# Decoder layer pair on one core: the opening reordered, five context copies moved to ScalarE, one residual add and its statistics moved to earlier blocks

## What was changed

Less is issued ahead: 32 unused products instead of 48 at the start, and the two runs of 5 and 9 around the first sums are gone. The first chunk's sums stand ahead of the second chunk's scores, piece 7 of the projections goes to another bank, and ScalarE repeats the reciprocals before it keeps piece 7. VectorE computes the third chunk's products behind the first chunk's division. Context lots 5, 7, 8, 11 and 12 are copied out of PSUM by ScalarE. The third group is turned back at block 23 instead of 24, its add is at block 24 and its statistics are at block 25, both instead of 26.

```diff
+        KEPT_BY_SCALAR = (5, 7, 8, 11, 12)
+
+        def wait_lots_kept(eng, last):
+            by_scalar = len([b for b in KEPT_BY_SCALAR if b <= last])
+            eng.wait_ge(s_ctx_kept, last + 1 - by_scalar)
+            if by_scalar:
+                eng.wait_ge(s_ctx_kept2, by_scalar)
...
                 if b >= 1:
-                    pe.wait_ge(s_ctx_kept, b)
+                    wait_lots_kept(pe, b - 1)
...
+        def keep_lot_act(act, b):
+            cols = lot_of(b)[3]
+            act.wait_ge(s_ctx_turned, b + 1)
+            act.activation(CT[:, :, cols], turned_bank(b)[:, :, 0:cols.stop - cols.start], ACT.Copy).then_inc(s_ctx_kept2, 1)
...
-        WARM = 48
+        WARM = 32
...
-        PIECE_BANK = (3, 4, 5, 6, 7, 6, 7, 6, 7)
+        PIECE_BANK = (3, 4, 5, 6, 7, 6, 7, 7, 7)
...
             project(pe, 0)
             project(pe, 1)
-            keep_clock(pe, 0, WARM // 8)
+            keep_clock(pe, 0, 6)
             opening_turn(pe, 1)
             local_scores(pe, 0)
             for n in range(2, 7):
                 project(pe, n)
+            local_sums(pe, 0)
             local_scores(pe, 1)
             project(pe, 7)
-            keep_clock(pe, 0, 5)
-            local_sums(pe, 0)
-            keep_clock(pe, 0, 9)
             local_spread(pe, 0)
...
             keep_piece(act, 6)
+            local_repeat(act, 0)
             keep_piece(act, 7)
+            bias_residual(act, 0)
             round_lots(act, range(0, 1))
-            local_repeat(act, 0)
-            bias_residual(act, 0)
...
             local_products(dve, 1)
-            local_products(dve, 2)
             local_invert(dve, 0)
             local_add_up(dve, 0)
             local_divide(dve, 0)
+            local_products(dve, 2)
             local_shift(dve, 1)
...
-            if t == 24:
+            if t == 23:
                 local_turn_back(pe, 2)
...
+            if TURN_LOT_AT.get(t - 1) in KEPT_BY_SCALAR:
+                keep_lot_act(act, TURN_LOT_AT[t - 1])
...
-            if t - 1 in TURN_LOT_AT:
+            if t - 1 in TURN_LOT_AT and TURN_LOT_AT[t - 1] not in KEPT_BY_SCALAR:
                 keep_lots(dve, [TURN_LOT_AT[t - 1]])
...
-            if t == 26:
+            if t == 24:
                 local_add(dve, 2)
+            if t == 25:
                 early_statistics(dve, 3, 2)
...
-                        pe.wait_ge(s_ctx_kept, CTX_LOTS if j == BLOCKS - 1 else j // 2 + 1)
+                        wait_lots_kept(pe, CTX_LOTS - 1 if j == BLOCKS - 1 else j // 2)
```

More of the change, by code:

```diff
@@ L127, in decoder_kernel @@
         s_normed = sem("norm_applied_by_vector")
-        s_ctx_turned, s_ctx_hi, s_ctx_lo, s_ctx_kept, s_idh = (sem(n) for n in (
-            "context_turned", "context_high", "context_low", "context_kept", "fp16_identity"))
+        s_ctx_turned, s_ctx_hi, s_ctx_lo, s_ctx_kept, s_idh, s_ctx_kept2 = (sem(n) for n in (
+            "context_turned", "context_high", "context_low", "context_kept", "fp16_identity", "context_lot_kept_by_scalar"))
         CN = VN[:, :, 0:P]
```

## What the kernel has to compute

```
x: (1, 1024, 128)   ctx: (1, 6404, 128)      all float32
x = x + local(ln(x))          # ln, q/k/v projections, softmax over 3 neighbours forward and 3 backward,
                              # 16 heads of 8; joined, + residual, ln, gelu(out @ Wo + bo)
x = x + xattn(ctx, ln(x))     # q = comb @ Wq + bq; k, v = ctx @ Wk + bk, ctx @ Wv + bv; softmax(q k^T) v over
                              # all 6404 rows; + residual, ln * gamma + beta
x = x + ffn(ln(x))            # spectral mixing, folded to one 128x128 matrix
x = x + causal_attention(ln(x))
x = x + second_xattn(ln(x), ctx)
x = x + moe(ln(x))            # 8 experts, top 2
```

## Where the time went without the edit

| | |
|---|---|
| time, median of 3 | 667.93 us (667.92 to 668.09) |
| profiled execution | 667.91 us, its span 665.9 us |
| TensorE busy | 623.1 us (94%) |
| VectorE busy | 557.0 us (84%) |
| ScalarE busy | 459.2 us (69%) |
| GpSimd busy | 311.6 us (47%) |
| 44 to 93 us: TensorE, VectorE, ScalarE busy | 42.32, 39.23, 33.42 of 49.00 us |
| granted TensorE clock in both of the stretches 0 to 12 us and 44 to 93 us | 1.00 |

### One profiled run, no edit

How to read it: one execution, slowest core, us unless ns; L and a number is a source line. 1 busy time by engine, 2 the same in 40 slices (tenths; PEclk the granted TensorE clock), 3 DMA queues, 4 the chain that set the end, 5 groups by cost and what they waited for, 6 DMA issues and landing times. The chain is left out here.

```text
span 665.9 us, 14897 instructions
## 1 busy us (share of the span) xinstructions
PE 623.1 (94%) x5771; PEld 468.7 (70%) x5771; DVE 557.0 (84%) x1166; ACT 459.2 (69%) x774; POOL 311.6 (47%) x414
## 2 busy tenths in 40 slices
PE   8998799999998898899999998999999889999993
PEld 6777689999988864233333367799989788677773
DVE  4878799999998758998887458999999993888887
ACT  2675788887877465456667757787878897866661
POOL 1576348575566750222210238297988876010001
PEclk9999999999999999999999999999999999999997
DMA  8200000000008001000000021211010000000001
GB/s 261 93 1 1 2 1 1 2 1 2 1 2 253 2 12 46 9 1 1 1 1 1 1 64 33 64 33 33 1 34 2 1 1 2 1 2 1 2 1 32
DMA packets 11101, 16.84 MB, mean 25 GB/s; under 512 B 1548, under 2 KB 8856, under 8 KB 10776
## 3 DMA queue, kind: packets, MB, share of 16 engines
q1 hardware_dynamic: 10888, 15.89, 8.0%
q10 hardware_dynamic: 144, 0.01, 0.0%
HBM read 10.13 MB, written 0.52 MB: 16 GB/s over the span
## 5 line engine op out<-in xcount | busy, mean ns | idle before, releaser
L1013 ACT ACTIVATE BIG<-BIG,PBIAS 128x512 f32<-128x512 f32 x208 | 143.6, 710 | 39.8 <-DVE BIG L1098 39.4
L1058 DVE TENSOR_TENSOR RM<-PS,RM 128x512 f32<-128x512 f32 x192 | 128.0, 676 | 19.9 <-ACT BIG L1033 16.5
L1033 ACT ACTIVATE BIG<-PS 128x512 f32<-128x512 f32 x208 | 119.8, 580 | 27.9 <-PE PS L948 23.9
L1098 DVE TENSOR_TENSOR BIG<-BIG,PS 128x512 f32<-128x512 f32 x200 | 131.7, 677 | 0.7 <-PE PS L994 0.7
L924 POOL TENSOR_TENSOR BIG<-BIG 128x512 f16<-128x512 f32 x96 | 111.7, 1165 | 11.0 <-ACT BIG L1018 4.0
L946 PE MATMUL PS<-QH,CT 128*128 128x256 f16 (+1 forms) x408 | 111.2, 273 | 3.7 <-DVE RM L1055 2.2
L976 PE MATMUL PS<-VN,BIG 128*128 128x129 f32 x832 | 111.7, 277 | 0.0
L948 PE MATMUL PS<-QH,CT 128*128 128x256 f16 (+1 forms) x408 | 111.2, 273 | 0.0
L947 PE MATMUL PS<-QL,CT 128*128 128x256 f16 (+1 forms) x408 | 111.2, 272 | 0.0
L1719 ACT ACTIVATE BIG<-PS 128x1024 f32<-128x1024 f32 (+3 forms) x96 | 73.7, 811 | 45.4 <-PE PS L1659 45.2
L976 PEld LDWEIGHTS PS<-VN,BIG 128*128 128x128 f32 x832 | 101.0, 191 | 0.9
(11 more groups left out here) (384 smaller groups left out, 1266.4 us busy)
## 6 DMA issues: line engine op xcount, KB each, us to landing
BIG<-BIG SPq DMA_DIRECT2D x2, 2048.0 KB, 8.6
VN<-in_ctx SPq DMA_DIRECT2D x1, 1664.0 KB
VN<-in_ctx SPq DMA_DIRECT2D x1, 1536.0 KB, 10.4
BIG<-in_L_ffn_W SPq DMA_DIRECT2D x6, 256.0 KB, 3.3
XN<-in_L_ffn_W SPq DMA_DIRECT2D x6, 256.0 KB, 2.9
BIG<-BIG SPq DMA_DIRECT2D x32, 32.0 KB, 1.8
XT<-in_L_ffn_W SPq DMA_DIRECT2D x4, 256.0 KB, 3.5
SQUARES<-in_squares SPq DMA_DIRECT2D x1, 960.0 KB, 6.5
```

The costliest lines, as they stand in the source:

```text
L1013: act.activation(slot(b), slot(b), ACT.Exp, bias=PBIAS[0:rows_of(chunk(b)[1]), :]).then_inc(s_pr, 1)
L1033: act.activation(slot(b), score_bank(b), ACT.Copy).then_inc(s_scc, 1)
L1058: dve.tensor_tensor(r, score_bank(b), r, ALU.max).then_inc(s_ring, 1)
L1098: dve.tensor_tensor(s2, s2, m.unsqueeze(1).broadcast_to([P, 2, QW]), ALU.subtract).then_inc(s_sub, 1)
```

## Expected

TensorE hardly idles after the opening and score-only blocks, so any start it gains there should carry to the end: 667.93 - 0.7 (opening) - 0.8 (blocks) = 666.4 us, range 664.8 to 668.0.

## Measured

The kernel now needs 1.0% more time.

The changed kernel took 674.17 us (median of four runs, 671.36 to 679.35) against 667.92 us before (667.36 to 668.09): a ratio of 1.0104 with a 95% interval of 1.0087 to 1.0122. It is 6.25 us slower, where 1.5 us less was forecast, and its own runs spread over 8 us where those of the kernel before spread over 0.7 us (18 later runs of the kernel before spread over 2.1 us). The profiled execution took 673.89 us, its span is 671.9 us.

What follows compares the result with a forecast made beforehand.

Steps and rivals of the forecast that it cites:

- 0.7 us gained in the opening: Opening, to 44 us: net gain of 0.3 to 1.1 us, say 0.7, after giving back time for the third chunk's products.
- 0.8 us in the blocks behind it: Score-only blocks, to 93 us: net gain of 0.4 to 1.5 us, say 0.8, from moved copies, add and statistics.
- 2.5 us gained before that: Opening: first turn 1.5 us sooner with 32 unused products; first division about 1 us nearer still by reordering the first sums.
- its slower case: Third products share VectorE with GpSimd throughout, ScalarE copies delay its other work: 668.5 us; slower by over 0.2% given 0.13.
- The price put on the third products: Opening, VectorE: third chunk's products between first division and second shift, 1.4 to 2.2 us given back.
- The five copies moved to ScalarE: Score-only blocks: about 3 us off VectorE; most of TensorE's 4.0 us copy waits change owner, lot 8 gains most.
- the moved add and statistics: Score-only blocks: moved, not removed; they leave TensorE's 2.2 us wait only as far as VectorE idles in blocks before.

## Looking back

### Why the prediction was wrong

**The main cause.** The changed kernel lost its time by one line: VectorE computes the third chunk's products behind the first chunk's division instead of ahead of its reciprocals. With that line alone put back, and all the rest of the change kept, the kernel took 667.63 us (ratio 1.0001 to the kernel before, interval 0.9990 to 1.0012) against 674.17 us with it (ratio 1.0104, interval 1.0087 to 1.0122). Behind the division the products delay the second chunk's shift from 25.29 to 27.53 us, TensorE idles 2.31 us ahead of the second chunk's sums, and its granted clock is 0.50, that is 1.2 GHz, from 34 to 44 us; with the line put back the idle time is gone and the clock is 1.00 from 24 us to the end of the opening. The first score product comes at 49.60 us instead of 43.35 us. Of these 6.25 us, 2.2 us are the later sums themselves (31.14 against 28.92 us), and the other 4.0 us are the half clock between the sums and the first score.

**The step that failed.** The forecast was 0.7 us gained in the opening, 0.8 us in the blocks behind it, and 666.4 us in all. The prediction read every duration of the opening at full clock. It took the unused products for filler that only stood in the way, saw that the third chunk's products had sat in idle time and would cost 1.4 to 2.2 us behind the division, and set them against 2.5 us gained before that. It never asked what TensorE would do in the meantime, and so put its clock at nothing; nor was the clock in its slower case, which stopped at 668.5 us. The 0.7 us gained came out as 5.28 us lost, about 4 us of it in the half-clock stretch. The Trainium skill, TensorE: Matmul & The Clock Gate, "What's actually happening", says that a gate sets the array's clock by how busy the engine has been recently, with 1.2 GHz as the idle level and 2.4 GHz as the busy one; the trace agrees, with 0.50 and 1.00 and nothing between them but averages over a change, and with products of one shape at 3.43 and 1.89 us.

**What was right in the opening.** The shorter start (32 unused products instead of 48) does start the first turn sooner (7.48 against 9.32 us), and the first division ends 1.0 us sooner, though the forecast was 2.5 us in all: the fall of the clock at 20 us made the second chunk's scores 1.5 us longer, and they stand ahead of the spread that the division waits for. The price put on the third products was about right too: 2.29 us for them, and a shift 1.2 us later than before.

**Which of the removed unused products mattered.** Sixteen fewer at the start, alone in the kernel before, gave 667.65 us (ratio 0.9993, interval 0.9983 to 1.0002), with a clock of 1.00 in the whole opening: harmless, and no gain that can be told from none. The fourteen around the first sums, put back in the changed kernel, held the clock up to 30 us and gave 673.73 us: they prevent the small fall at 20 us and not the large one. So taking unused products away was not the cause of the loss.

**The clock and not only the order.** The direct price is the 4.0 us above, in one pair of traces. The spread of the runs points the same way. The changed kernel with unused products put into both gaps ran six times between 669.56 and 674.80 us, with mean granted clocks from 0.997 down to 0.989; an estimate, 0.008 times a span of 671 us, gives 5.4 us, against 5.2 us between the two times. The changed kernel's runs go from 671.36 us (clock 0.990) to 679.35 us (0.978): 0.012 times 671 is 8.1 us, against 8.0 us. The agreement is in part luck: the mean also takes in 4 to 7 us at 0.50 behind the last product, which cost nothing, and in 37 runs of the kernel before means of 0.992 to 0.997 did not go with the time. More telling is the one run of the filled kernel at 0.997, as high as any run of the kernel before: at 669.56 us it is 1.5 us slower than the kernel before beside it, with the changed blocks in it, so the new order at full clock would account for no more than that. But that is one run, and which stretches were slow in a run without a profile is not known.

**The blocks.** Forecast was 0.8 us gained; with the blocks' part alone the kernel took 670.36 us, 2.3 us more than the kernel before beside it. From the first score to the first value product the changed blocks took 1.3 us more than before in profiled runs without a half-clock stretch there, and 0.5 us more in runs with one. Two terms failed. The five copies moved to ScalarE did change the owner of the waits, as forecast, but took nothing off them (4.0 us before, 4.2 us after): a copy of 1024 columns takes 1.02 us there, behind a score copy, against 0.68 us on VectorE. And the moved add and statistics now stand between the last maxima and the joined maximum that TensorE turns: the 2.2 us wait became 1.9 and 0.3 us. With that move alone the kernel took 668.50 us (ratio 1.0010, interval 1.0001 to 1.0020). How much of the remaining 1.5 us the copies cost is open: the profiles place 0.4 us there, and differ most in parts that the two programs have in common. A run with the copies alone was not made.

**The parts do not add up fully.** With the opening put back as a whole, 2.3 us of the 6.25 us stay; with the products alone put back, nothing stays, though the changed blocks are still there. In that kernel the first score product stands 1.0 us sooner than before (43.35 against 44.32 us). But with the opening unchanged it stood anywhere from 43.05 to 44.48 us in three profiled runs, so it is not shown that the rest of the new opening earned the 2.3 us back.

**What stays open** is what exactly lets the clock fall. In the changed kernel with the fourteen unused products put back, filling 1.9 us of the idle time ahead of the second chunk's sums brought the median from 673.73 us (four runs) to 671.85 us (six runs), with intervals of the ratio that overlap, and one run to a clock of 0.997, but not the others; in the profiled run the clock still fell. So that the idle time takes part in it is likely and not shown, and it is not the whole of it: the line that was moved brought the fall, but by what exactly stays open. Near each fall in the opening stand a chunk's sums, 18 small products in 1.9 us; a run in which they alone were changed was not made, and the same sums run at full clock in the kernel before.

### What to carry to other kernels

Before work is moved out of an engine's idle time and behind something on its full chain, follow the delay to TensorE: a gap there can cost more in the ten microseconds after it than it lasts. When a kernel issues unused products, find out by a run of its own which of them hold the clock and which only fill time; here the sixteen at the start could go, and the gap that mattered, 2.31 us where there had been 0.15 us, opened at a place that had no unused products before or after. Where the runs of a changed kernel suddenly spread by a per cent, compare their granted clocks early, and look in a trace where the slow stretches lie, as those behind the last product count in the mean and cost nothing.

### What the runs showed of the hardware

The clock fell after gaps much shorter than the time it then stayed low: 2.31 us idle were followed by 10 us at 0.50 in the changed kernel and by nearly 14 us in the one with the first fourteen unused products put back; 0.93 us idle and a run of narrow sums were followed by 3 us. In the blocks, waits of 1.92 and 0.30 us were followed by 3 us at 0.50 in the kernel with the blocks' part alone, while the changed kernel kept 1.00 after the same two waits and the kernel before kept 1.00 after a wait of 2.23 us; with 16 fewer products at the start the same blocks, with the same wait of 2.23 us, fell to 0.50. The length of a gap alone does not tell whether a fall follows.

The same 48 products at the very start took 8.03, 8.18 and 6.76 us in three profiled runs, one of each kernel that has them:

```profile
1.45 8.18 PE L577 MATMUL PS<-ONES 128*128 128x256 f16 x48 [1.45 <-POOL VTAIL L696]
```

```profile
1.45 6.76 PE L577 MATMUL PS<-ONES 128*128 128x256 f16 x48 [1.45 <-POOL VTAIL L696]
```

The first is of the kernel with the blocks' part alone, the second of the kernel with only the add and statistics moved. The first score product follows it, at 44.48 and at 43.05 us, so in these traces the start alone moves it by 1.4 us. The Trainium skill, in the section named above, says that the number of slow products at a kernel's start varies from run to run. The trace agrees: the products start 0.21 us apart up to 7.1 us in the first of these runs and up to 4.3 us in the second, and 0.11 us apart after that. The granted-clock column reads 1.00 there all the same, in the kernel before too (0.21 us apart up to 6.9 us), so the 1.00 given for its first 12 us holds only from 6.9 us on.
